# An attention block by head pairs, with the gates turned in the drain and no dummy products in the filling

### What does this kernel compute?

```python
mod = (_silu(L0_c) @ L0_wmod).reshape(2, 6, 1, -1)
sa, ca, ga, sb, cb, gb = (mod[:, n] for n in range(6))
ga, gb = (2 * (g >= 0) - 1) * jnp.maximum(jnp.abs(g), 0.25)          # for g = ga and gb
h = _layernorm(x) * (1 + ca) + sa
q, k, v = h @ w_q.T, h @ w_k.T, h @ w_v.T                             # 16 heads of 8 channels
weights = softmax(einsum('bqhd,bkhd->bhqk', q, k) * 8 ** -0.5)
x = x + ga * (einsum('bhqk,bkhd->bqhd', weights, v).reshape(2, 1024, 128) @ w_o.T)
h = _layernorm(x) * (1 + cb) + sb
xf = h.reshape(-1, 128)                                              # tokens sorted by expert:
y = gelu(ragged_dot(xs, w1, tokens_per_expert)); ys = ragged_dot(y, w2, tokens_per_expert)
ffn = zeros.at[tok].add(ys * expert_weight)                          # tok covers the first 512 rows
x = x + gb * (ffn + bias)
```

### What does the change do?

Each step's four column tiles change from one key tile of four heads to two key tiles of two heads (one pair); the second pair follows in steps 4 to 7 of the unit. The value products get 18 columns in place of 9 (two heads and two columns of ones), and each unit's result is in an even and an odd part that are added in the division. The result is copied in two halves. The column products stand 15 steps ahead in place of 11, the value products 13 in place of 9 and the copy of the result 6 in place of 2; the row maxima keep their leads. The gates' products, copies, spill and load move from the filling to the drain, and the later divisions and output projections to the experts. All dummy products in the filling and two of the groups between the loads are removed.

```diff
-    VC = HD + 1
+    VC = 2 * HD + 2
+    HKT = KT // 2
+    DIV = 13
-    COL_HEADS = [1, 3, 0, 2]
-    TAIL_HEADS = [1, 0, 3, 2]
+    COL_PLACE = [(1, 0), (1, 1), (0, 0), (0, 1)]
+    TAIL_PLACE = [(1, 0), (0, 0), (1, 1), (0, 1)]
...
         def send_output(eng, u_next, half, g):
-            eng.wait_ge(s["acc_copied"], u_next)
-            for j in range(QH):
-                rows = slice(j * HD, (j + 1) * HD)
-                at = j * (P // QH)
-                eng.dma_start(raw_rows[half, g][rows, :], o_sb[at:at + HD, :]).then_inc(s["o_sent"], 16)
-                sums = o_sb[at + HD:at + VC, :].rearrange("p (o n) -> p o n", o=1).to_broadcast([1, HD, CH])
-                eng.dma_start(sum_rows[half, g][rows, :].rearrange("(o d) n -> o d n", o=1), sums).then_inc(s["o_summed"], 16)
+            eng.wait_ge(s["acc_copied"], 2 * u_next)
+            for par, odd in COL_PLACE:
+                rows = slice(par * 2 * HD, (par + 1) * 2 * HD)
+                at = group_of(par, odd) * (P // QH)
+                eng.dma_start(raw_rows[odd, half, g][rows, :], o_sb[at:at + 2 * HD, :]).then_inc(s["o_sent"], 16)
+                sums = o_sb[at + 2 * HD:at + VC, :].rearrange("p (o n) -> p o n", o=1).to_broadcast([2, HD, CH])
+                eng.dma_start(sum_rows[odd, half, g][rows, :].rearrange("(o d) n -> o d n", o=2), sums).then_inc(s["o_summed"], 16)
...
             def values(n):
...
-                    ac.activation(v_all[:, (tile // TB) * (G // B):(tile // TB + 1) * (G // B), tile % TB, :, 0:HD],
-                                  ps[:, V_BANK[n], t * P:(t + 1) * P].rearrange("p (q j d) -> p q j d", q=G // B, j=QH),
-                                  ACT.Copy).then_inc(s["v_made"], 1)
+                    groups = slice((tile // TB) * (G // B), (tile // TB + 1) * (G // B))
+                    src = ps[:, V_BANK[n], t * P:(t + 1) * P].rearrange("p (q j w d) -> p q j w d", q=G // B, j=2, w=2)
+                    for pair in range(2):
+                        ac.activation(v_all[:, groups, tile % TB, pair:QH:2, pair * HD:(pair + 1) * HD],
+                                      src[:, :, :, pair, :], ACT.Copy).then_inc(s["v_made"], 1)
...
-            def copy_acc(u_next):
+            def copy_acc(u_next, half):
...
-                ac.activation(o_sb[:, :], acc, ACT.Copy).then_inc(s["acc_copied"], 1)
+                part = slice(half * CH // 2, (half + 1) * CH // 2)
+                ac.activation(o_sb[:, part], acc[:, part], ACT.Copy).then_inc(s["acc_copied"], 1)
...
-                    if p == 1 and start_of(i, q, LEAD_ACC):
-                        copy_acc(stream(i, q, LEAD_ACC)[0] + 1)
+                    if p in (1, 2) and start_of(i, q, LEAD_ACC):
+                        copy_acc(stream(i, q, LEAD_ACC)[0] + 1, p - 1)
...
             pe.wait_ge(s["resid_made"], 4)
-            keep_warm(8)
...
             pe.wait_ge(s["h_made"], 4)
-            keep_warm(12)
...
-                if q < -LEAD_COL and (par == 0 or q in BESIDE):
...
-                    pe.matmul(misc if par else acc, q_buf[buf][other, pair, t * P:(t + 1) * P],
-                              k_buf[buf // 2][other, pair, a * 512:(a + 1) * 512], start=True, stop=True)
...
             def col_tile(i, q, p):
-                pair, par = col_head(i, q, p) // 2, col_head(i, q, p) % 2
+                par, odd = col_place(i, q, p)
+                pair, tile = kt // HKT, 2 * (kt % HKT) + odd
                 if kt == 0 and p == 0:
                     pe.wait_ge(s["m_rows_a"], 32 * (u + 1))
-                if kt == 0 and p == 1:
+                if kt == HKT and p == 0:
                     pe.wait_ge(s["m_rows_b"], 32 * (u + 1))
...
-                    elif p == 1 and row and not value:
-                        busy_group()
...
+            pool.wait_ge(s["h2_made"], 1)
...
+            for n in range(1, NCH):
+                divide(n, 0, DIV)
...
-LEAD_ACC = 2
-LEAD_VALUE = 9
+LEAD_ACC = 6
+LEAD_VALUE = 13
 LEAD_COL = LEAD_VALUE + 2
-LEAD_MB = LEAD_COL + 2
+LEAD_MB = LEAD_COL - 2
 LEAD_MA = LEAD_MB + 4
 LEAD_ROW = LEAD_MB + 9
```

More of the change, by code:

```diff
@@ L192, in adaln_block @@
         T_BANK = [2, 3, 2, 3]
[L195 to L199, removed]
-        TAIL = STEPS - LEAD_ROW + 1
[L203 to L207, removed]
+        PIECES = {-22: ("proj", 5), -21: ("values", 3), -20: ("proj", 6), -19: ("proj", 7), -17: ("clear", 0)}
+        PREPARE = {-16: (0,), -15: (1,), -14: (2, 3), -12: (4,), -11: (5, 6)}
+        TAIL = STEPS - LEAD_ROW + 1
+        HEADS_IN = {0: (0, 1), TAIL + 2: (2,), 2 * KT + 4: (3,)}
+        LATE = (None, 3, 3, 5)
+        DIVIDE = {2: (0, 0, 2), 4: (0, 2, 4), 5: (0, 4, 6), 6: (0, 6, 7), KT: (0, 7, 9), KT + 1: (0, 9, 11),
+                  KT + 2: (0, 11, 13)}
+        TAIL_PIECES = {TAIL: ("gates", 0), TAIL + 1: ("proj", 0), TAIL + 5: ("norm", 0),
+                       TAIL + 6: ("ff1", 0), TAIL + 8: ("expert", 0)}
         RING = (4, 5, 7)
         TAIL_RING = (0, 1, 4, 5, 7)
-        SKIPS = (12, 28)
+        SKIPS = (13, 29)
         def turned_max(i, q, pair):
[L215 to L219, removed]
             found = start_of(i, q, LEAD_MB if pair else LEAD_MA)
@@ L355, in load_q @@
             for par in range(2):
-                src = q_rows.rearrange("(g r two) w n -> g two w r n", r=2, two=2)[g, par][:, :, half * CH:(half + 1) * CH]
+                src = q_rows.rearrange("(g two r) w n -> g two w r n", r=2, two=2)[g, par][:, :, half * CH:(half + 1) * CH]
                 eng.dma_start(q_buf[buf][HG * par:HG * par + ROWS, :, :], src).then_inc(q_in[buf], 16)
@@ L360, in load_k @@
             for par in range(2):
-                src = k_rows.rearrange("(g r two) w n -> g two w r n", r=2, two=2)[g, par]
+                src = k_rows.rearrange("(g two r) w n -> g two w r n", r=2, two=2)[g, par]
                 eng.dma_start(k_buf[buf][HG * par:HG * par + ROWS, :, :], src).then_inc(k_in[buf], 16)
@@ L390, in load_heads @@
             groups = slice(b * (G // B), (b + 1) * (G // B))
-            eng.dma_start(heads_t[:, n, :], raw_rows[half, groups].rearrange("g r n -> (g r) n")).then_inc(hd_in[n], 16)
-            eng.dma_start(resid[:, n, :], sum_rows[half, groups].rearrange("g r n -> (g r) n")).then_inc(hd_in[n], 16)
+            for odd in range(2):
+                for sums, rows in ((0, raw_rows), (1, sum_rows)):
+                    dst = odd_part[:, n, sums, :] if odd else (resid if sums else heads_t)[:, n, :]
+                    eng.dma_start(dst, rows[odd, half, groups].rearrange("g r n -> (g r) n")).then_inc(hd_in[n], 16)
         @block.sync
@@ L437, in step @@
             def step(i, q):
[L438 to L444, removed]
                 if start_of(i, q, LEAD_MA):
@@ L450, in step @@
                     send_max_rows(sp, u + 1, t, 1)
+                if type(i) is int and i > 0 and q == TAIL + 1:
+                    for n in range(2):
+                        sp.dma_start(w1_sb[n][:, :], w1_v[:, n, :]).then_inc(s[f"w1_in{n}"], 16)
+                    sp.wait_ge(s["gate_t_sb"], 1)
+                    sp.dma_start(gate_rows[:, :], gate_t[:, :]).then_inc(s["gate_spilled"], 16)
+                    for n in range(2):
+                        sp.dma_start(w2_sb[n][:, :, :], w2_v[:, n, :, :]).then_inc(s[f"w2_in{n}"], 16)
+                    sp.wait_ge(s["gate_spilled"], 16)
+                    sp.dma_start(gate_b[:, :, :], gate_rows.rearrange("(o e) t -> o e t", o=1).to_broadcast([P, E, FT])).then_inc(s["gate_b_in"], 16)
                 if start_of(i, q, LEAD_ACC):
@@ L519, in _ @@
             pool.memset(one_rows[:, :, :], 1.0).then_inc(s["fills_made"], 1)
-            pool.memset(v_all[:, :, :, :, HD:VC], 1.0).then_inc(s["v_ones"], 1)
+            pool.memset(v_all[:, :, :, :, :], 0.0).then_inc(s["v_ones"], 1)
+            pool.wait_ge(s["v_ones"], 1)
+            for pair in range(2):
+                pool.memset(v_all[:, :, :, pair:QH:2, 2 * HD + pair:2 * HD + pair + 1], 1.0).then_inc(s["v_ones"], 1)
             pool.memset(ones[:, :], 1.0).then_inc(s["ones_made"], 1)
@@ L613, in step @@
             def step(i, q):
-                if start_of(i, q, LEAD_MA):
+                if start_of(i, q, LEAD_MA) and q > -LEAD_MA:
                     split_max(stream(i, q, LEAD_MA)[0] + 1, 0)
@@ L625, in step @@
                     residual2(n)
+                if q == -LEAD_MA - 2:
+                    split_max(1, 0)
                 if type(i) is int and i > 0 and q in DIVIDE:
                     divide(*DIVIDE[q])
[L628 to L633, removed]
-            pipeline(pool, step)
+            pipeline(pool, step)
+            pool.wait_ge(s["h2_made"], 1)
+            pool.wait_ge(s["gbb_tok_made"], 1)
+            pool.wait_ge(s["xn_made"], NT)
+            for n in range(CT, NT):
+                pool.tensor_tensor(x_sb[:, n, :], x_sb[:, n, :], gbb_tok[:, n // TB, :], ALU.add).then_inc(s["x_biased"], 1)
+            for n in range(1, NCH):
+                divide(n, 0, DIV)
         @block.scalar
```

(62 more changed lines are left out.)

108 lines of the change are left out of this document (49 added, 59 removed).

### Where does the old version spend its time?

One profiled execution on the slowest core, in us unless ns is written; L12 is line 12 of the kernel. 1 busy time (PEld: TensorE's weight loads), 2 busy tenths in 40 slices (PEclk: granted clock), 3 DMA queues, 4 the chain that ended last, 5 costly groups with the idle time before them and its releaser, 6 DMA issues.

```text
span 423.3 us, 8549 instructions
## 1 busy us (share of the span) xinstructions
PE 402.4 (95%) x2492; PEld 117.7 (28%) x2492; DVE 361.5 (85%) x414; ACT 321.2 (76%) x643; POOL 76.5 (18%) x150
## 2 busy tenths in 40 slices
PE   7989899999999999999999999999999999999996
PEld 6541222222222222222222222222222122344442
DVE  6969989999999999999999999999999855566442
ACT  2473288989989989989899899899898999523332
POOL 3037300500000000000000000000004795910000
PEclk9899899999999999999999999999999999999999
DMA  6295260121002111210210021102107132053310
GB/s 165 68 270 141 89 211 0 17 56 29 23 13 62 24 29 25 46 33 13 56 27 21 11 61 22 28 23 49 33 15 284 28 103 60 12 160 115 97 52 25
DMA packets 28779, 27.49 MB, mean 65 GB/s; under 512 B 4930, under 2 KB 23876, under 8 KB 28628
## 3 DMA queue, kind: packets, MB, share of 16 engines
q1 hardware_dynamic: 28320, 27.01, 23.4%
q10 hardware_dynamic: 436, 0.20, 0.2%
HBM read 16.39 MB, written 9.45 MB: 61 GB/s over the span
## 4 chain that ended last, share of the span: by engine, by line
PE 41%; DVE 28%; issue 16%; ACT 6%; POOL 3%; DMA 2%; SPq 1%; ACTq 1%; DVEq 1%; POOLq 0%
DVE negmax L897 24%; PE ps L1124 12%; PE ps L1076 11%; ACT probs L729 6%; PE ps L1154 5%; PE ps L1147 5%; PE ps L1099 5%; POOL rec L557 1%; DVE xn L826 1%; POOL rec_step L552 1%; POOL rec_step L555 1%; DMA x_sb<-in_L_attn_x_dram 1%; PE ps L1139 1%; PE ps L1027 1%; DMA resid<-sum_rows 1%
## 5 line engine op out<-in xcount | busy, mean ns | idle before, releaser
L897 DVE TENSOR_REDUCE negmax<-ps 128x1 f32<-128x1024 f32 x256 | 300.9, 1219 | 13.2 <-PE ps L1076 10.1
L729 ACT ACTIVATE probs<-ps 128x512 f32<-128x512 f32 x512 | 263.9, 610 | 27.7 <-PE ps L1099 26.8
L1099 PE MATMUL ps<-q_buf,k_buf 50*128 50x512 bf16 x512 | 163.9, 385 | 2.7 <-ACT probs L729 0.3
L1076 PE MATMUL ps<-k_buf,q_buf 48*128 48x512 bf16 x512 | 152.4, 382 | 9.4 <-DVE negmax L897 3.2
L1124 PE MATMUL ps<-probs,v_st 128*9 128x512 f32 x1024 | 133.9, 595 | 0.7 <-ACT o_sb L718 0.7
L1076 PEld LDWEIGHTS ps<-k_buf,q_buf 48*128 48x128 bf16 x512 | 35.0, 94 | 160.2 <-DVE negmax L897 148.2
L1099 PEld LDWEIGHTS ps<-q_buf,k_buf 50*128 50x128 bf16 x512 | 39.8, 93 | 51.8 <-ACT probs L729 44.8
L607 POOL TENSOR_TENSOR mparts<-negmax,zeros 128x8 bf16<-128x8 f32 x32 | 6.5, 203 | 257.0 <-DVE negmax L897 257.0
L923 DVE TENSOR_TENSOR probs<-probs,gate_b 128x512 f32<-128x512 f32 x32 | 24.9, 782 | 24.7 <-ACT probs L711 24.7
L711 ACT ACTIVATE probs<-ps 128x512 f32<-128x512 f32 x32 | 19.1, 597 | 35.3 <-PE ps L1147 35.2
L1147 PE MATMUL ps<-h_t,w_sb 128*128 128x512 f32 x64 | 32.7, 595 | 0.2 <-ACT probs L729 0.2
(11 more groups left out here) (103 smaller groups left out, 180.2 us busy)
## 6 DMA issues: line engine op xcount, KB each, us to landing
w_sb<-in_L_ffn_w_dram SPq DMA_DIRECT2D x16, 256.0 KB, 2.8
q_buf<-q_rows SPq DMA_DIRECT2D x32, 96.0 KB, 2.1
k_buf<-k_rows SPq DMA_DIRECT2D x16, 192.0 KB, 3.2
gate_b<-gate_rows SPq DMA_DIRECT2D x1, 2048.0 KB, 7.1
q_rows<-split SPq DMA_DIRECT2D x3, 384.0 KB, 3.3
v_st<-v_all SPq DMA_DIRECT2D x8, 144.0 KB, 2.2
x_sb<-in_L_attn_x_dram SPq DMA_DIRECT2D x4, 256.0 KB, 4.4
q_buf<-mrow_sb SPq DMA_DIRECT2D x64, 2.0 KB
```

The lines of the kernel that those rows point to most:

```text
L729: ac.activation(probs[:, kt % PRING, col_head(i, q, p), :], ps[:, ring_bank(i, q, "exp", p), :], ACT.Exp, scale=SCALE).then_inc(s["exp_don ...
L897: v.tensor_reduce(negmax[:, pair, par, t:t + 1], row_scores[m % 2].rearrange("p a k -> p (a k)"), AX.X, ALU.max, negate=True).then_inc(s[" ...
L1076: mm = pe.matmul(row_scores[m % 2][:, a, :], q_buf[buf][rows, pair, t * P:(t + 1) * P], k_buf[buf // 2][rows, pair, a * 512:(a + 1) * 512] ...
L1099: pe.matmul(ps[:, ring_bank(i, q, "exp", p), :], k_buf[buf // 2][rows, pair, kt * P:(kt + 1) * P], q_buf[buf][rows, pair, :], start=True, ...
```

### What were the times without the change?

| | |
|---|---|
| time, median of 3 runs | 426.54 us (425.96 to 426.68) |
| the profiled execution's own time | 425.1 us |
| its span in the profile | 423.3 us |
| TensorE matmul busy | 402.4 us (95%) |
| VectorE busy | 361.5 us (85%) |
| ScalarE busy | 321.2 us (76%) |
| GpSimd busy | 76.5 us (18%) |
| granted TensorE clock, mean of the span | 0.991 |

### What happened to the run time?

Change in run time: +19.8%.

| | before | after |
|---|---|---|
| time, median (range) of 4 runs each | 426.61 us (425.96 to 427.04) | 510.5 us (508.95 to 511.14) |
| the profiled execution's own time | 425.1 us | 510.6 us |
| its span in the profile | 423.3 us | 508.8 us |
| granted TensorE clock, mean of the span | 0.991 | 0.913 |

The change makes the kernel slower: ratio 1.1977, 95% interval 1.1936 to 1.2017. It is well above the forecast of 463 us and the range of 438 to 477 us. Where one run of a kernel was over 1.5% above its fastest, its ratio leaves that run out, which concerns one run each of the experiments with the row products and with the eight small transfers.

The account below looks back on a forecast made before the run. VectorE's row maxima were taken to set the pace mid-kernel (2.37 us a step), fed by TensorE. Terms: 426.5 + 42 (waits) - 8.5 (drain) + 3 (filling) = 463 us, 80% range 438 to 477 us.

Parts of the forecast that it names:

- Main cause: SyncE's in-order queue: output copy moved just ahead of sending the second pair's maxima, so their rows reach the column products late.
- The wait at TensorE: Column products want the second pair's rows at about 216.7 us, rows land about 220.5 us: a wait of 3.8 us.
- What the wait costs VectorE: Row maxima: VectorE's buffered maximum hides 1.0 us of each wait, leaving 2.8 us in each of 15 units, +42 us.
- The drain: From last row maximum to first expert product: shorter by four of its eleven column steps, -8.5 us off 23.3 us.
- The filling: Start of the kernel: clock falls earlier without dummy products and values have twice the copies, +3 us.
- The rival: Second pair's rows land in time after all, so only drain and filling count: 421 us; chance of faster 0.16.

Follow-up runs that it names:

- the row products: Kernel after the change, plus 14 repeated row products (48 rows of the array) ahead of the wait for the second pair's maxima in each unit: 507.66 us.

### Why the forecast had the direction and the cause right and the size too small

The forecast was 463 us, with 438 to 477 us as its range; the kernel took 510.5 us in place of 426.6.

**Main cause: right.** Of the 83.9 us that the change costs, 69.3 come from one place in the order of SyncE's queue. The forecast said that the copy of a unit's result now comes just ahead of the sending of the second pair's maxima, that SyncE's queue issues in order, and that the column products would wait for those rows. This is what happens. In the kernel after, the eight output transfers hold the queue from 220.94 to 226.19 us, while rows that have been ready since 222.30 us stand behind them; TensorE waits for such rows 15 times, 49.8 us in all. Two runs show it from both sides. With the output sent one step later, behind the maxima, and all else of the change in place, the kernel took 441.2 us, 69.3 less. With eight small transfers of a constant ahead of the second pair's maxima, the kernel before took 490.6 us, 65 more than the 425.7 of that kernel without them. The page "DMA: Bandwidth & Descriptors" of the Trainium skill, section "Issuing engines are not separate DMA queues", says of the sequencer's time to initiate a transfer that it "is usually small relative to the DMA itself". The trace agrees for one transfer, with some 0.65 us for an issue of the output and 2.2 us until it lands; but eight issues in a row hold the queue for 5.2 us, longer than the landing of 1.82 us that TensorE waits for.

**The wait at TensorE: right in size.** Forecast 3.8 us, measured 3.3 on average (49.8 / 15); 13 of the 15 took 3.2 to 3.9 us. The forecast had the rows wanted 6.6 us behind the start of the value products, though the three steps of 2.37 us that it counts make 7.1, and landed 10.4 us behind it; the trace has 7.0 and 10.4 us at the wait that ends at 228.86 us. The landing took 1.82 us where 2.1 was taken from larger loads.

**What the wait costs VectorE: the step that failed.** The forecast took 1.0 us off each wait, as hidden by the maximum that VectorE still has buffered, and came to 2.8 us in each of 15 units, 42 us. The stretch from the first to the last row maximum grew by 75.1 us. Two things were mis-sized or missing.

- Nothing is hidden in the end. With 14 dummy products of 128 by 128 on TensorE ahead of each wait in this stretch, which held the clock at 1.00 behind it, VectorE still lost 3.15 us, and 0.47 more one maximum later: 3.6 us per wait. TensorE's stop holds ScalarE's column work as well (its idle time ahead of the first exponential behind the wait was 3.46 us); that the 0.47 us are the two coming back into step is read from the order in time. 14 waits lie in the stretch: 50 us.
- The clock had no term in the sum of the middle. Behind each stop the granted clock fell to 0.50, the level of 1.2 GHz, for three to seven microseconds, and VectorE's second idle time there was 1.1 to 2.0 us in place of 0.47. Holding the clock with those dummy products made the kernel 14.9 us faster, although they made a stop of 3.2 us of their own in the first unit: about 18 us. The page "TensorE: Matmul & The Clock Gate" of the Trainium skill, section "HAM oscillation — how this bites in real kernels", tells of a kernel whose TensorE waited for a transfer in each round of its loop and whose clock fell in each; the trace agrees, with 0.50 behind the waits.

That leaves 75.1 - 50 - 18 = 7 us, in short stops that are there as well with the output sent one step later, where the stretch is 7.1 us longer than before. Two of them lie one pass of the loop over four units apart and begin at ScalarE. This row of the timeline of the kernel after shows the first; 99.8 us later ScalarE stands for 1.91 us at the same place of the loop:

```profile
188.49 3.05 ACT L745 ACTIVATE probs<-ps 128x512 f32<-128x512 f32 x6 [2.10 <-PE ps L1081]
```

Within 0.2 us of the start of each of these stops the trace has the start of a transfer of instructions (8 KB, at 186.54 and at 286.52 us), and of a second one some 2 us later. With the output sent one step later the same stands at both of its stops. The kernel before has no such stop, and no transfer of instructions at all from 149 to 312 us. This points to ScalarE waiting for instructions where its loop turns back, but no run took it apart. A later stop is TensorE waiting for GpSimd, which begins the division ahead of its split of the maxima (0.67 us, and 1.47 with the output sent one step later).

**The drain: right in kind, half the size.** The forecast took off 8.5 us for four steps of columns fewer; the measured change is -4.1 us (23.3 to 19.2), as one of the 15 waits, 1.97 us, lies in the drain and the granted clock fell behind it, to 0.50 from 426 to 428 us. With the output sent one step later the drain is 7.3 us shorter than before.

**The filling: right in size.** Forecast +3 us; the first row maximum came 2.9 us later. Taking only the dummy products out of the kernel before cost 3 us as well (429.3 against 426.2 us), but its first row maximum came only 1.3 us later (27.22 against 25.89 us), so the two 3 us aren't the same; what makes up the rest of the 2.9 us wasn't taken apart.

**The experts: a term that was missing.** They got 11.6 us longer (63.1 to 74.6), where the forecast had nothing. TensorE stopped 4.19 us for weights which the queue had issued only at 446.81 us, behind the last unit's output and the loads of heads, and went on for some 3 us at half clock; loading the last heads behind the weights, in the kernel with the output one step later, took 3.7 us off the experts, 1.1 of them at the stop for the gates. The late divisions run on GpSimd beside the gate products on VectorE, whose mean went from 782 to 1290 ns, and three stops of 1.64, 1.24 and 1.38 us lie there. In the kernel before these products took 0.98 to 1.32 us while GpSimd still divided, and 0.69 us once it had finished. That the divisions slow the gate products is read from this overlap in time; no run took it apart.

**The rival** was that the rows would land in time after all, at 421 us. They didn't, in any of 15 units. Even with the order in the queue mended the kernel took 441 us, so the rival's price was wrong too: by the spans, the shorter drain (-7.3 us) is outweighed by the filling (+2.9), the short stops (+7.1) and the experts (+14.8, with a stop of 5.84 us for the load of the gates).

### What carries over to other kernels?

When a change moves work whose end is followed by transfers, write down the new order of the queue that issues them, and look for the send that another engine needs soon: eight issues of 0.65 us ahead of it are a stop of several microseconds in every round, and one place in the program order is worth 69 us here. Price a stop of a busy TensorE at its full length, without taking off what a neighbour has buffered, and add what the granted clock costs behind it (here 3.6 us and about 1.3 us for a wait of some 3.4 us). Price the stage that receives the moved work too, not only the one that loses it.

### What was not expected of the hardware?

Not all dummy products kept the granted clock up: 14 products on 48 rows by 128 columns ahead of the wait left it at its higher level behind 5 of 14 waits (in an execution of 514.3 us), the same number on 128 by 128 behind all 14 (in one of 495.3 us). What made the difference was not taken apart further.

The time for which a queue is held by one issue isn't the same for all small transfers: the eight of the output took 5.2 us, eight of a constant tile 3.50 us, the two of the maxima 1.37 us.
